# Two cross attentions: probabilities turned on VectorE in 32x32 blocks and moved through DRAM

## The edit

The transposes of the probabilities on TensorE and the PSUM bank for them go. VectorE turns each unit of 128 x 256 probabilities in 32x32 blocks into `turned` (the first two units in the middle of their own slot, the other two early in the next), four transfers store it to DRAM in the order of the blocks, and one fetches it back as `pT`, with the context row on the partition. The columns of `pT` now stand group by group, so the value projections read contiguous columns. In layer 1 the freed bank becomes a third bank for the keys, and the split of the output weights at the start goes from VectorE to GpSimd. The context rows `cn` are kept for 2 batches rather than 4 and are loaded apart from the transposed context. VectorE's loop over tiles begins and ends ahead of the output addition, in the middle of a tile; layer 1's `store_heads` of one slot moves behind the addition.

```diff
+        probs_row = nc.dram_tensor(n + "probs_row", [KC * 4, S, 4, UNITS * S], F32, kind="Internal").ap()
...
-        cn = sb("cn", [P, BT, KC, H])
+        cn = sb("cn", [P, 2, KC, H])
...
+        turned = sb("turned", [P, KC * 4, UNITS * S])
...
-        Kb = [bank("Kb0"), bank("Kb1")]
+        Kb = [bank(f"Kb{j}") for j in range(3 if L1 else 2)]
         SSb = bank("SSb")
         Sb = [bank("Sb0"), bank("Sb1")]
-        PTb = bank("PTb")
...
+        def key_bank(j):
+
+            return Kb[j % G % 3 if L1 else j % 2]
+
+        def key_held(j):
+
+            g = j % G
+            return j - ((2, 2, 5)[g] if g < 3 else 3) if L1 else j - 2
...
-                sp.dma_start(cn[:, b, :, :], d["ctx"][i * BT + b][0:LAST, :].rearrange("(c p) n -> p c n", p=P)
-                             ).then_inc(ctx_in[b].sem, 16)
+
+            def load_context_rows(i, b, wait=True):
+
+                if wait:
+                    sp.wait_ge(pc_done.sem, pc_done.after(i, HC * (b - 1)))
+                sp.dma_start(cn[:, b % 2, :, :], d["ctx"][i * BT + b][0:LAST, :].rearrange("(c p) n -> p c n", p=P)
+                             ).then_inc(cn_in[b % 2].sem, 16)
+
+            def store_probs(i, b):
+
+                sp.wait_ge(pt_turned.sem, pt_turned.now(i, 2 * (b + 1)))
+                for a in range(4):
+                    sp.dma_start(probs_row[:, :, a, :].rearrange("m k n -> k m n"), turned[S * a:S * (a + 1), :, :]
+                                 ).then_inc(pt_stored.sem, 16)
+
+            def fetch_probs(i, b):
+
+                sp.wait_ge(cn_in[b % 2].sem, cn_in[b % 2].now(i, b // 2 + 1))
+                sp.sem_inc(gate, 1)
+                sp.wait_ge(pt_stored.sem, pt_stored.now(i, b + 1))
+                sp.dma_start(pT[:].rearrange("p c (a n) -> p c a n", a=4),
+                             probs_row.rearrange("(c j) k a n -> (j k) c a n", c=KC)).then_inc(pt_moved.sem, 16)
...
+                    store_probs(i, b)
                     send_last(i, b, nxt)
+                    fetch_probs(i, b)
+                    if (b + 1 < BT or nxt) and not (first and b == 0):
+                        load_context_rows(i + (b + 1) // BT, (b + 1) % BT)
...
-                pe.wait_ge(k_sq.sem, k_sq.after(t, j - 1))
+                pe.wait_ge(k_sq.sem, k_sq.after(t, key_held(j) + 1))
...
-            def transpose_probs(t, b, p):
-                pe.wait_ge(pn_done.sem, pn_done.now(t, UNITS * b + 2 * p + 2))
-                pe.wait_ge(pt_copied.sem, pt_copied.after(t, 2 * b + p))
-                for v in range(2):
-                    for c in range(KC):
-                        at = v * KC + c
-                        m = pe.transpose(PTb[:, at * P:(at + 1) * P], pr[:, 2 * p + v, c * P:(c + 1) * P], ident[:])
-                m.then_inc(pt_done.sem, 1)
-
             def weigh_context(t, b):
-                pe.wait_ge(pt_copied.sem, pt_copied.now(t, 2 * (b + 1)))
+                pe.wait_ge(pt_moved.sem, pt_moved.now(t, b + 1))
                 pe.wait_ge(pc_copied.sem, pc_copied.after(t, HC * b))
                 for h in range(HC):
                     for c in range(KC):
-                        m = pe.matmul(PC[h][:, :], cn[:, b, c, h * P:(h + 1) * P], pT[:, c, :],
+                        m = pe.matmul(PC[h][:, :], cn[:, b % 2, c, h * P:(h + 1) * P], pT[:, c, :],
                                       start=c == 0, stop=c == KC - 1)
                     m.then_inc(pc_done.sem, 1)
...
-                    wide = PC[z][:, :].rearrange("p (b a j q) -> p a b j q", b=2, a=4, j=J)
+                    wide = PC[z][:, :].rearrange("p (b a n) -> p a b n", b=2, a=4)
                     for a in range(4):
                         g = 4 * z + a
                         for c in range(HC):
-                            w = pcT[:, c, :, z * J * P:(z + 1) * J * P].rearrange("p b (j a q) -> p a b j q", j=J, a=4)
-                            m = pe.matmul(wide[:, a], wv[:, c, g * HD:(g + 1) * HD], w[:, a],
+                            w = pcT[:, c, :, a * P + z * J * S:a * P + (z + 1) * J * S]
+                            m = pe.matmul(wide[:, a], wv[:, c, g * HD:(g + 1) * HD], w,
...
-                    if g in (LEAD, LEAD + 2):
-                        for t, b in back(i, s, 1, cur, prev):
-                            transpose_probs(t, b, g // 2)
...
-                dve.wait_ge(pt_done.sem, pt_done.after(t, 2 * (b - 1) + v // 2 + 1))
+                dve.wait_ge(pt_turned.sem, pt_turned.after(t, 2 * (b - 1) + v // 2 + 1))
...
-            def copy_probs(t, b, p):
-                dve.wait_ge(pt_done.sem, pt_done.now(t, 2 * b + p + 1))
+            def turn_probs(t, b, p):
+
+                dve.wait_ge(pn_done.sem, pn_done.now(t, UNITS * b + 2 * p + 2))
                 if p == 0:
+                    dve.wait_ge(pt_moved.sem, pt_moved.after(t, b))
+                else:
                     dve.wait_ge(pc_done.sem, pc_done.after(t, HC * b))
-                    dve.wait_ge(pc_copied.sem, pc_copied.after(t, HC * b))
-                dve.tensor_copy(pT[:, :, 2 * p * P:2 * (p + 1) * P].rearrange("k c (v r) -> k v c r", v=2),
-                                PTb[:, :].rearrange("k (v c r) -> k v c r", v=2, c=KC)).then_inc(pt_copied.sem, 1)
+                for v in (2 * p, 2 * p + 1):
+                    w = dve.transpose(turned[:, :, v * S:(v + 1) * S], pr[:, v, 0:LAST])
+                w.then_inc(pt_turned.sem, 1)
...
-                            copy_probs(t, b, g // 2)
-                            if g == LEAD:
-                                turn_last(t, b)
+                            turn_probs(t, b, 1)
+                            turn_last(t, b)
...
-                        for t, p in pair_before(i, s, cur, prev):
-                            store_heads(t, p)
...
+            def slot_from_output(i, s, cur, prev, nxt):
                 second_piece(i, s, prev, nxt)
                 if cur:
+                    turn_probs(i, s, 0)
...
+                    if s == 0:
+                        for t, p in pair_before(i, s, cur, prev):
+                            store_heads(t, p)
...
+            def tile_to_output(i, cur, prev, nxt):
+                for s in range(OUT_SLOT):
+                    slot_to_output(i, s, cur, prev, nxt)
+                    slot_from_output(i, s, cur, prev, nxt)
+                slot_to_output(i, OUT_SLOT, cur, prev, nxt)
+
+            def tile_from_output(i, cur, prev, nxt):
+                slot_from_output(i, OUT_SLOT, cur, prev, nxt)
+                for s in range(OUT_SLOT + 1, BT if cur else 0):
+                    slot_to_output(i, s, cur, prev, nxt)
+                    slot_from_output(i, s, cur, prev, nxt)
+
+            def run_from_output():
+
+                tile_to_output(0, True, False, 2)
+                tile_from_output(0, True, False, 2)
+                tile_to_output(1, True, True, 2)
+                with dve.Fori(1, tiles - 2) as i:
+                    tile_from_output(i, True, True, 2)
...
+                    tile_to_output(i + 1, True, True, 2)
+                tile_from_output(tiles - 2, True, True, 1)
+                tile_to_output(tiles - 1, True, True, 0)
+                tile_from_output(tiles - 1, True, True, 0)
+                tile_to_output(tiles, False, True, 0)
+                tile_from_output(tiles, False, True, 0)
```

More of the change, by code:

```diff
@@ L221, in cross_attention @@
         gate = ctx.semaphore(n + "gate")
-        ctx_in = [sig(f"context_loaded{b}", 1, 16 * 2) for b in range(BT)]
+        ctx_in = [sig(f"context_columns_loaded{b}", 1, 16) for b in range(BT)]
+        cn_in = [sig(f"context_rows_loaded{j}", 2, 16) for j in range(2)]
         ln_sum = sig("ln_stats", 1)
@@ L253, in cross_attention @@
         pn_done = sig("probs_normed", BT * UNITS)
-        pt_done = sig("probs_transposed", BT * 2)
-        pt_copied = sig("pT_copied", BT * 2)
+        pt_turned = sig("probs_turned_in_blocks", BT * 2)
+        pt_stored = sig("probs_stored", BT, 16 * 4)
+        pt_moved = sig("probs_moved", BT, 16)
         last_turned = sig("last_probs_turned", BT)
@@ L321, in _ @@
                          ).then_inc(key_weights, 16)
-            for s in ctx_in:
+            for s in ctx_in + cn_in + [pt_stored, pt_moved]:
                 s.prime(sp)
@@ L351, in send_last @@
                 sp.wait_ge(last_turned.sem, last_turned.now(i, b + 1))
-                sp.dma_start(last_row[b % 2].rearrange("(v a q) -> a v q", v=UNITS, a=4),
-                             last_rows[S - 1:P:S, :].rearrange("a (v q) -> a v q", v=UNITS)
+                sp.dma_start(last_row[b % 2].rearrange("(a n) -> a n", a=4), last_rows[S - 1:P:S, :]
                              ).then_inc(last_sent.sem, 16)
@@ L377, in _ @@
             load_context(0, 0)
+            load_context_rows(0, 0, False)
             if not L1:
@@ L386, in _ @@
                 load_context(0, b)
+                if b == 1:
+                    load_context_rows(0, 1, False)
             tile(0, True, True)
@@ L397, in _ @@
```

(53 more changed lines are left out.)

## The computation

```python
q = rmsnorm((x_normed @ Wq + bq).heads(16, 128), qn_w)
k = rmsnorm((ctx @ Wk + bk).heads(4, 128), kn_w)      # one key head for 4 query heads
v = (ctx @ Wv + bv).heads(4, 128)
probs = softmax(q @ k.T / sqrt(128) + mask)           # 16 heads x 32 tokens x 257 rows
x = x + (probs @ v).merge_heads() @ Wo
```

## The kernel as it stood

| | |
|---|---|
| measured time | 3668.98 us |
| profiled execution: time, span | 3675.1 us, 3673.3 us |
| TensorE busy (matmul) | 3384.1 us, 92% |
| TensorE busy (weight load, overlaps) | 2264.3 us, 62% |
| VectorE busy | 2261.4 us, 62% |
| ScalarE busy | 1874.7 us, 51% |
| GpSimd busy | 78.0 us, 2% |
| mean granted TensorE clock | 0.969 |
| DMA | 147.98 MB, 40 GB/s over the span |

### One profiled run, no edit

The page is one execution under the profiler, slowest core; times in us unless marked ns, Lnnn a source line. Parts: engine busy times, 40 slices in busy tenths (PEclk is TensorE's granted clock), DMA queues, the critical chain, the costliest instruction groups (busy, mean ns, idle before and its releaser), DMA issues. The chain is left out here.

```text
span 3673.3 us, 75484 instructions
## 1 busy us (share of the span) xinstructions
PE 3384.1 (92%) x25760; PEld 2264.3 (62%) x25760; DVE 2261.4 (62%) x5629; ACT 1874.7 (51%) x5129; POOL 78.0 (2%) x132
## 2 busy tenths in 40 slices
PE   7999999999998989978886899999999999987799
PEld 4666666666662335556764567667666666666555
DVE  4555555565542227568886677777777777767732
ACT  5656566565545653356553454555554555534421
POOL 0000000000000000000000000000000000000000
PEclk9999999999998999999998899999999999998899
DMA  4111111111111020000002111111111111101000
GB/s 137 52 43 52 43 52 43 52 43 52 44 36 75 1 102 29 12 3 6 6 6 86 38 42 44 38 43 44 36 46 44 36 44 42 40 30 49 1 9 14
DMA packets 117808, 147.98 MB, mean 40 GB/s; under 512 B 11969, under 2 KB 95553, under 8 KB 116033
## 3 DMA queue, kind: packets, MB, share of 16 engines
q1 hardware_dynamic: 117696, 146.54, 12.4%
HBM read 138.91 MB, written 7.60 MB: 40 GB/s over the span
## 5 line engine op out<-in xcount | busy, mean ns | idle before, releaser
L436 PE MATMUL x_Kb<-x_cT,x_wk 128*128 128x257 f32 x3072 | 777.1, 388 | 38.5 <-ACT x_sq L695 31.2
L436 PEld LDWEIGHTS x_Kb<-x_cT,x_wk 128*128 128x128 f32 x3072 | 555.5, 192 | 212.1 <-issue 83.8
L473 PE MATMUL x_PC<-x_pT,x_cn 128*128 128x512 f32 x1024 | 473.3, 605 | 19.5 <-issue 9.0
L715 ACT ACTIVATE x_pr<-x_pr,x_ntop 128x257 f32<-128x257 f32 x512 | 260.9, 510 | 299.9 <-DVE x_ntop L962 158.3
L473 PEld LDWEIGHTS x_PC<-x_pT,x_cn 128*128 128x128 f32 x1024 | 184.7, 190 | 260.4 <-issue 257.7
L695 ACT ACTIVATE x_sq<-x_Kb 128x257 f32<-128x257 f32 x512 | 195.1, 381 | 277.0 <-DVE x_kT L945 269.8
L945 DVE TENSOR_SCALAR x_kT<-x_Kb,x_vecs 128x257 f32<-128x257 f32 x512 | 247.1, 483 | 98.0 <-PE x_Kb L436 95.2
L455 PE MATMUL x_Sb<-x_kT,x_qT 128*32 128x257 f32 (+1 forms) x4096 | 276.4, 384 | 5.0 <-DVE x_pr L965 3.4
L721 ACT ACTIVATE x_pr<-x_pr,x_rps 128x257 f32<-128x257 f32 x512 | 241.6, 500 | 49.8 <-DVE x_rps L975 48.0
L982 DVE COPY x_pT<-x_PTb 128x512 f32<-128x512 f32 x256 | 176.9, 691 | 119.1 <-PE x_PTb L465 118.8
L996 DVE SCALAR_TENSOR_TENSOR x_pcT<-x_last,x_cT,x_PC 128x512 f32<-128x512 f32 x256 | 189.3, 741 | 57.2 <-PE x_PC L473 52.5
(11 more groups left out here) (313 smaller groups left out, 5963.9 us busy)
## 6 DMA issues: line engine op xcount, KB each, us to landing
x_cT<-in_ctxT SPq DMA_DIRECT2D x128, 257.0 KB, 2.8
x_cn<-in_ctx SPq DMA_DIRECT2D x128, 256.0 KB, 3.0
x_last<-x_last_row SPq DMA_DIRECT2D x128, 256.0 KB, 3.7
e_w<-in_e_w SPq DMA_DIRECT2D x3, 1152.0 KB, 7.7
c_staged_heads<-in_c_wqk SPq DMA_DIRECT2D x2, 1536.0 KB, 9.7
x_wq<-in_x_wq SPq DMA_DIRECT2D x1, 2048.0 KB, 7.8
x_wo<-in_x_wo SPq DMA_DIRECT2D x1, 2048.0 KB, 13.3
x_last_row<-x_last_rows SPq DMA_DIRECT2D x128, 2.0 KB
```

The source lines that it names most:

```text
L436: m = pe.matmul(Kb[j % 2][:, 0:SE], wk[:, c, g * HD:(g + 1) * HD], cT[:, b, c, :], start=c == 0, stop=c == HC - 1)
L473: m = pe.matmul(PC[h][:, :], cn[:, b, c, h * P:(h + 1) * P], pT[:, c, :], start=c == 0, stop=c == KC - 1)
L715: act.activation(pr[:, v, :], pr[:, v, :], ACT.Exp, bias=ntop[:, u:u + 1], scale=1.0 if L1 else -1.0, accum_out=ps[:, u:u + 1]).then_inc(e ...
```

## Measured

Faster: a run takes 2.2% less time than it did.

The changed kernel takes 3589.17 us (median of 4 runs, 3579.51 to 3591.5) against 3669.4 us for the kernel before in the same comparison: ratio 0.9779, 95% interval 0.9766 to 0.9791. That is 80 us off where 129 us were forecast. The profiled execution has a span of 3588.2 us and a mean granted TensorE clock of 0.968, as before (0.969).

A forecast was written before the change was run, and what follows sets the result against it. The prediction took TensorE to bound both cross attentions. Its terms, 154 + 20 - 45 = 129 us off 3669, gave 3540 us, with a range of 3475 to 3670.

The forecast's parts named there:

- The transposes cost 154 us, all on TensorE's path: Both cross attentions: removing 1,024 probability transposes, 154.2 us busy, 1.2 us in each of 128 slots, all on TensorE's path.
- TensorE is busy 1151.7 of 1180 us, so it is the bound: Layer 0's cross attention: TensorE's busy time in that stretch was taken to show that it bounds the work.
- The third bank takes back 20 us: Layer 1's key products: a third bank should recover some 20 of 31.2 us of waits for the squares.
- The terms add up: Whole kernel: gains of 154 and 20 us less 45 us of costs were summed to 129 us off 3669.
- The trip through DRAM is the price: Probabilities' way through DRAM: latency is the real price, 5 us to store, 4 to fetch, in a 15 us loop.
- the forecast's 18.4 us for an average slot of layer 0: Layer 0: average slot length, 1180 / 64, set against the loop of about 15 us beside TensorE.
- VectorE's delays cost 45 us: Charged against the gain: 20 us of new waits in layer 0's short slots, 25 us for VectorE's delays in both layers.
- 20 of them new waits in the short last slot of a tile: Layer 0: each tile's last slot, without query projection or output, is shorter than the loop; 20 us of new waits.
- where 2.3 were forecast: VectorE: turning 128x1024 values takes about 2.3 us a slot, in place of two PSUM copies.

## Review

### Why the forecast had the direction right and the gain too large

The main cause: what bounds the key products in both layers is their way out of PSUM through two banks, and the transposes of the probabilities mostly filled the time in which TensorE would have waited for it. The gain of 80 us hangs on the third key bank of layer 1, for which the transposes' bank was freed. With that bank alone taken away again, the kernel without a single transpose took 3663.65 us, 74 us more than with it, and all but the time of the kernel before (3667.82). So the direction was right with some luck: it came mostly from the term that the forecast priced at 20 us, and not from the one that it priced at 154.

- *The transposes cost 154 us, all on TensorE's path.* This is the step that failed, twice. The size: 154.2 us is the busy time of records whose ends overlap the next product. From start to start a transpose took 0.109 us, 111 us in all; making every transpose twice added 107 us. The path: time that is added to TensorE is paid, time that is taken away is paid back only where nothing else ends as late. In layer 1 with two key banks, the change without the transposes took a tile from 79.21 to 79.41 us; in layer 0 it gave 1.24 of the 3.48 us a tile. The 79.41 hold what the rest of the change costs there too: of the 0.87 us a slot, a slot's first five keys, where the transposes had stood, got back 0.14 to 0.31 us in three of the four slots (medians, to the fifth key's start), but took 0.57 us more in the second, where the first key's square came 0.7 us later than before. The reading "TensorE is busy 1151.7 of 1180 us, so it is the bound" misled, since the transposes that filled the wait were counted as busy.

- *The third bank takes back 20 us.* Mis-sized: it was priced at the waits shown before the change (31.2 us), which hold only a part of what two banks cost. In a slot's last three keys no transposes stood, and the bank took 42 us off (201.7 us over the 64 slots before, 202.0 in the changed kernel with two banks, 159.7 with three); the trace before shows 24.8 us of that as idle time, all at the eighth key, since the modelled end of the product before covers part of each wait. In the first five keys the transposes filled the wait: 337.5 us before, 337.1 with two banks and no transposes, 289.3 with three. Some of these 48 us came back as longer waits of the sums of squares behind them (21.4 us after 9.3). From the start of a key product to the end of its square took 2.0 to 2.1 us in the first five keys of a tile's third slot and up to 2.9 in its last three, where those steps queue behind the softmax (medians, layer 1 with two banks). Half of that, 1.0 to 1.4 us, is how often two banks let a key begin; a third of it, 0.7 to 1.0, how often three do; a product takes 0.87. The Trainium skill has this as a rule, on its page "Perfetto Trace Analysis", section "Optimizing Tensor Performance": independent groups should go round different PSUM banks, so that emptying one overlaps the next group's products. The runs agree, with 74 us for one bank.

- *The terms add up.* They didn't. In layer 1 a tile took 79.21 us with two banks and the transposes, 79.41 with two banks and none, 76.14 with three banks and the transposes' time put back, 74.75 with three and none. Removal without the bank gave nothing, the bank beside the transposes' time 3.07 us, both 4.46.

- *The trip through DRAM is the price.* It took 8.4 us from the turn of a batch's second half to the landed fetch (0.90 to 9.28 us into layer 0's shortest slot, taking the fetch's median of 3.7 us), where about 10 were estimated (1.2 for the turn, 9 for stores and fetch), and in that slot it lands 0.4 us before TensorE weighs the context, at 9.71 us. So in steady tiles TensorE didn't wait for it. The room was smaller than the forecast's 18.4 us for an average slot of layer 0: the stretch to 1240 us behind that figure holds some 140 us of the core attention (the last product of layer 0's cross attention ends at 1100 us), and a slot took 16.5 us (66.15 / 4). The trip does cost time at the end of each layer, where nothing covers it. The last weighing of layer 1 in the changed kernel, in TensorE's waits (us, times, longest) and in the windows around it (length, busy us by engine, granted clock, DMA):

```profile
PE x_PC L502 <- DMA x_pT<-x_probs_row: 9.3, 1, 9.3
```

```profile
3180.00:3197.00 17.00, 15.95 (x111) 11.89 (x113) 11.34 (x35) 8.09 (x23) 0.00 (x0) 1.00 0.32 94
3197.00:3210.00 13.00, 4.30 (x22) 1.57 (x12) 6.33 (x18) 2.87 (x8) 0.00 (x0) 0.81 0.32 96
3210.00:3217.00 7.00, 6.04 (x8) 2.38 (x8) 1.07 (x2) 0.00 (x0) 0.00 (x0) 0.62 0.09 30
```

  TensorE waits 9.3 us, its granted clock falls from full (2.4 GHz) to a mean of 0.62, partly the lower level of 1.2 GHz, and the products of the last weighing step at 0.85 us at first, where they stepped at 0.43 before the change. From the last slot's first key to the end of the last weighing took 27.0 us before and 33.9 after; in layer 0, 22.4 and 29.8. That is 14 us, which the forecast didn't have.

- *VectorE's delays cost 45 us* (20 of them new waits in the short last slot of a tile). That they cost something held, the place and the size didn't. In layer 0 they came in the slot after it. VectorE ends its copy of the last batch's weighed context 2.37 us into that slot, 1.03 before the change (medians), and TensorE's transposes of the next tile's tokens wait for it, in the changed kernel

```profile
PE x_PC L444 <- DVE x_pcT L1028: 8.2, 14, 0.6
```

  where the kernel before has no such wait. ScalarE, late with the last unit of the softmax (2.27 us into the slot, 0.93 before), is also late with the first keys. Layer 0's first slot is 0.33 us longer than before the change, 1.2 us longer than without its transposes it should be. With a third key bank in layer 0 too it is still 0.89 us too long, with the wait for the copy still there (8.8 us in 14): an estimate of 14 us over 16 tiles. Moving the turn of the blocks behind the third and fourth scores gave nothing (3594.94 us), since the copy still ended at 2.18 us, so that cost is seen in the trace and not removed; whether a better place for the turn exists stays open. In layer 1 about 1 us a tile came with the branch of VectorE's loop (last section); the rest there is not priced. The turns themselves took 1.53 us a slot (196.0 us in 128 slots) where 2.3 were forecast.

The sum as measured: 16 x 1.24 + 16 x 4.46 = 91 us, less 14 us at the two ends, 77 us; the medians say 80. Of the 3.48 us a tile that layer 0 could have got back, 1.24 came, 1.42 more with the third bank, and the rest is the first slot's. What layer 0 left lying could mostly be had: a third key bank there brought the kernel to 3560.97 us, near the forecast, because that layer's eighth bank had been freed and not used.

### What to carry to other kernels

Before pricing the removal of work from a busy engine, ask what else ends there: if the products around it go through two PSUM banks, compare the time from a product's start to its bank's release, divided by the number of banks, with the product itself. Work between them is free up to the difference, and the bank that its removal frees may be worth more than the work. The idle time that the trace shows before such products may be only a part of the wait: here 24.8 us of 42 in the last three keys. Doubling a suspected cost measures what adding it costs, not what removing it gives.

### What the runs showed of the hardware that was not expected

VectorE's loop in layer 1 grew from 323 to 332 recorded instructions a tile, and in the changed kernel instructions are fetched anew in every tile. The page of the kernel before has

```profile
q14 instruction: 47, 0.38, 0.0%
```

and the changed kernel 109 packets on that queue, five a tile in layer 1's loop, where there were none during the loop before. Behind the branch VectorE stood idle for 1.46 us in the run whose loop closes at the end of a tile. A slot took about 1 us less wherever the branch was not ahead of it, 12 to 14 us over the loop's 13 iterations; moving the loop's end to the output addition moved that cost and did not save it. It moved TensorE's waits too: with the loop closed at the end of a tile, the keys of layer 1 waited 1.7 us for the squares instead of 9.1, and the transposes of the tokens (both layers) 19.9 us for VectorE's copy instead of 8.2. The Trainium skill says, on its page "Runtime: NRT & Kernel Launch", section "Instruction fetch mechanics", that a taken branch whose target is no longer held forces a fetch before execution goes on; the trace agrees. No run here changed the loop's size alone, so that its size is the reason is not shown, and what a smaller one would give is not measured.
